# Attention values in two passes instead of three, denominators from a GpSimd sum of p, q/k products dealt out over slots

### Which function is being tuned?

```python
xt = x.reshape(B, C, N).transpose(0, 2, 1)
qkv = (xt @ W_qkv + b_qkv).reshape(B, N, N_HEADS, 3 * D_K)
q, k, v = jnp.split(qkv, 3, axis=-1)
attn = jax.nn.softmax(jnp.einsum('bihd,bjhd->bhij', q, k) * SCALE, axis=-1)
res = jnp.einsum('bhij,bjhd->bihd', attn, v).reshape(B, N, N_HEADS * D_K)
x = (res @ W_out + b_out + xt).transpose(0, 2, 1).reshape(B, C, H, W)
y = relu6(w_guide @ mean(x, axis=(2, 3)))           # the gate
y = relu6(batch_norm(w_fuse @ y))
out = x + y[:, :, None, None]
```

### What does the change do?

The values take two matmuls a step: v_hi and v_lo of a head stand side by side as one stationary operand of 128 columns ("vv"), so p_hi and p_lo each pass once; rows 0 to 63 of ps_o then hold the products with v_hi, rows 64 to 127 those with v_lo. ScalarE copies the lower half to SBUF and VectorE adds it to the upper ("join"), which frees ps_o before the denominators are there. GpSimd adds up a half's eight p_raw (7 additions), ScalarE and GpSimd split the sum, and two matmuls against ones give the denominators on all partitions. VectorE makes all 16 p_lo of a head and the next batch's x_lo; GpSimd normalises six of eight heads; ScalarE adds the gate and issues the loads of x. The q/k products go in parts of two matmuls over the steps, ps_p has two banks and ps_m one; values trail scores by 2 steps instead of 3, and p_hi has 3 buffers instead of 4.

```diff
-LAG = 3
-SCORE_BANKS, HI_BUFS, LO_BUFS, RAW_BUFS = 3, 4, 3, 3
+ADDS = KT - 1
+LAG = 2
+SCORE_BANKS, HI_BUFS, LO_BUFS, RAW_BUFS = 3, 3, 3, 3
...
+QK_PARTS = 6
+QK_EARLY_AT = {11: (0,), 12: (1,), 13: (2,), 14: (3,), 15: (4, 5)}
+QK_AT = {i: (1, i) for i in range(QK_PARTS)}
...
-POOL_LO = (4, 7, 10, 13)
...
+SUM_SPLIT, DEN, RCP = (9, 18), (12, 22), (15, 25)
+BOTTOM, JOIN, NORM, RES = (15, 18), (16, 19), (19, 29), (20, 30)
...
         def _(pool):
...
+            def add(b, g):
+
+                h, u = divmod(g, UNITS)
+                half, kt = divmod(u, KT)
+                pool.wait_ge(p_raw_done, n_step(b, g))
+                if kt > 1:
+                    pool.wait_ge(p_added, n_add(b, add_of(g) - 1))
+                so_far = p_raw[:, (g - 1) % RAW_BUFS, :] if kt == 1 else p_sum[:, half, :]
+                nc.gpsimd.tensor_tensor(out=p_sum[:, half, :], in0=so_far, in1=p_raw[:, g % RAW_BUFS, :],
+                                        op=ALU.add).then_inc(p_added, 1)
+
+            def split_sum(b, h, half):
+                pool.wait_ge(sum_hi_done, n_head_half(b, 2 * h + half))
+                nc.gpsimd.tensor_tensor(out=sum_lo[:, :], in0=p_sum[:, half, :], in1=sum_hi[:, :].bitcast(F32),
+                                        op=ALU.subtract).then_inc(sum_lo_done, 1)
+
+            def normalise(b, h, half, before):
+
+                if h % 2:
+                    pool.wait_ge(*before)
+                pool.wait_ge(join_done, n_head_half(b, 2 * h + half))
+                pool.wait_ge(rcp_in, n_head_half_dma(b, 2 * h + half))
+                nc.gpsimd.tensor_tensor(out=res[rows(h), half, :], in0=res[rows(h), half, :],
+                                        in1=side[rows(h), :], op=ALU.mult).then_inc(norm_done, 1)
...
         def _(act):
...
+                        act.wait_ge(p_lo_done, n_step(b, g - RAW_BUFS))
+                        act.wait_ge(p_added, n_add(b, add_of(g - RAW_BUFS)))
                     nc.scalar.activation(p_raw[:, g % RAW_BUFS, :], ps_s[:, g % SCORE_BANKS, :], ACT.Exp,
                                          scale=SCALE).then_inc(p_raw_done, 1)
...
+                nc.scalar.activation(sum_hi[:, :], p_sum[:, half, :], ACT.Copy).then_inc(sum_hi_done, 1)
...
+                nc.scalar.activation(side[rows(h + 1), :], ps_o[DK:P, half, :], ACT.Copy).then_inc(bottom_done, 1)
...
         def _(dve):
...
+            def split_x(b, j):
+                dve.wait_ge(x_hi_done, n_x(b, j))
+                cols = (slice(None), j % CK, half_cols[j // CK])
+                nc.vector.tensor_tensor(out=x_lo[cols], in0=x_raw[:, :], in1=x_hi[cols].bitcast(F32),
+                                        op=ALU.subtract).then_inc(x_lo_dve, 1)
...
+                nc.vector.tensor_tensor(out=res[rows(h), half, :], in0=ps_o[0:DK, half, :], in1=side[rows(h + 1), :],
+                                        op=ALU.add).then_inc(join_done, 1)
...
         def _(pe):
...
                 to = ps_o[:, half, :]
                 pe.wait_ge(p_hi_done, n_step(b, g))
-                mm(to, v_hi[:, kt, cols], p_hi[:, g % HI_BUFS, :], start=(kt == 0), stop=False)
-                mm(to, v_lo[:, kt, cols], p_hi[:, g % HI_BUFS, :], start=False, stop=False)
...
-                mm(to, v_hi[:, kt, cols], p_lo[:, g % LO_BUFS, :], start=False, stop=(kt == KT - 1)).then_inc(pv_ps, 1)
...
+                mm(to, vv[:, kt, h, :], p_hi[:, g % HI_BUFS, :], start=(kt == 0), stop=False)
+                pe.wait_ge(p_lo_done, n_step(b, g))
+                mm(to, vv[:, kt, h, :], p_lo[:, g % LO_BUFS, :], start=False, stop=(kt == KT - 1)).then_inc(pv_ps, 1)
+
+            def den(b, h, half):
+
+                free(1 - half)
+                pe.wait_ge(sum_lo_done, n_head_half(b, 2 * h + half))
+                mm(ps_p[:, 1 - half, :], ones[:, :], sum_hi[:, :], start=True, stop=False)
+                mm(ps_p[:, 1 - half, :], ones[:, :], sum_lo[:, :], start=False, stop=True).then_inc(den_ps, 1)
```

More of the change, by code:

```diff
@@ new lines @@
+QK_EARLY_AT = {11: (0,), 12: (1,), 13: (2,), 14: (3,), 15: (4, 5)}
+QK_AT = {i: (1, i) for i in range(QK_PARTS)}
+QK_LOW = (2, 1)
+MAX_UNITS = 2 * KT
+MAX_AT = {4 + i: i for i in range(12)}
+MAX_LATE_AT = {i: 12 + i for i in range(4)}
+SHIFT1_AT, SHIFT0_AT = 5, 13
+COPY1_AT, COPY0_AT = 1, 9
+OUT_AT = {(h, u): (*of, m, bank) for h, of in {3: (0, 0), 4: (0, 1), 5: (1, 0), 6: (1, 1)}.items()
+          for m, (u, bank) in enumerate(((7, 0), (8, 1), (9, 0), (10, 1)))}
+OUT_AT |= {(6, u): (2, 0, m, bank) for m, (u, bank) in enumerate(((11, 0), (13, 0), (14, 1), (15, 0)))}
@@ new lines @@
+OUT_AT |= {(7, u): (2, 1, m, 1) for m, u in enumerate((1, 3, 5, 7))}
+TAIL_OUT_AT = {(h, u): (PAIRS - 1, h, m, bank) for h in range(2)
+               for m, (u, bank) in enumerate(((7, 0), (8, 1), (9, 0), (10, 1)))}
+SUM_SPLIT, DEN, RCP = (9, 18), (12, 22), (15, 25)
+BOTTOM, JOIN, NORM, RES = (15, 18), (16, 19), (19, 29), (20, 30)
+X_LOAD_AT = {6: (3, 7, 10, 13), 7: (0, 4, 8, 12)}
+X_AT = {6: (6, 9, 12, 15), 7: (3, 7, 11, 15)}
+GATE_AT = {(2, 3): ("gate1",), (2, 8): ("gate2",)}
+ADD_GATE_AT, STORE_AT, ACC_AT = (9, 10, 11, 12), (10, 11, 12, 13), (1, 2, 3, 4)
@@ L60, in beside, with due @@
+V_PARTS = 2
+def due(table, h, u):
+    return [(h - at // UNITS, half) for half, at in enumerate(table) if at % UNITS == u and h >= at // UNITS]
 def beside(h, u):
     items = []
[L63 to L71, removed]
+    if u in MAX_LATE_AT:
+        items.append(("max", h, MAX_LATE_AT[u]))
+    if u in MAX_AT and h + 1 < HEADS:
+        items.append(("max", h + 1, MAX_AT[u]))
@@ L75, in beside, with whole @@
         items.append(("shift", h + 1, 0))
-    return items
+    if u in QK_AT and h + 1 < HEADS:
+        items.append(("qk", h + 1, *QK_AT[u]))
+    if u in QK_EARLY_AT and h + 2 < HEADS:
+        items += [("qk", h + 2, 0, part) for part in QK_EARLY_AT[u]]
+    if (h, u) in OUT_AT:
+        items.append(("out", *OUT_AT[h, u]))
+    for of, half in due(DEN, h, u):
+        items.append(("den", of, half))
+    return items
+def whole(item):
+    return item[0] == "qk" and item[3] == QK_PARTS - 1
 def tail(h, u):
     items = []
-    if h == 0 and u in TAIL_OUT_AT:
-        items.append(("out", PAIRS - 1, *TAIL_OUT_AT[u]))
+    if (h, u) in TAIL_OUT_AT:
+        items.append(("out", *TAIL_OUT_AT[h, u]))
     if (h, u) in GATE_AT:
@@ L86, in tail, with add_of @@
     return items
[L89 to L99, removed]
+TAIL = [i for h in range(3) for u in range(UNITS) for i in tail(h, u)]
+def add_of(g):
+    h, u = divmod(g, UNITS)
+    half, kt = divmod(u, KT)
+    return (2 * h + half) * ADDS + max(kt, 1) - 1
 def attention_block_kernel(nc, x, w_qkv, b_qkv, w_out, b_out, w_guide, w_fuse, gamma, beta, mean, var, out):
@@ L135, in attention_block_kernel @@
         res_lo = sb("res_lo", [P, TOK], F32R)
-        den_rows = sb("den_rows", [32, HALF])
+        p_sum = sb("p_sum", [P, 2, HALF])
+        sum_hi = sb("sum_hi", [P, HALF], F32R)
+        sum_lo = sb("sum_lo", [P, HALF], F32R)
+        side = sb("side", [P, HALF])
         res = sb("res", [P, 2, HALF])
@@ L318, in copy_q @@
                     sp.wait_ge(score_ps, n_step(b, (h - 1) * UNITS + half * KT + KT - 1))
+                else:
+                    sp.wait_ge(qk_hi_done, n_qk(b, 2 * h + half))
                 sp.dma_start(q_shift[0:DK, half, :].bitcast(F32),
@@ L342, in spread_rcp @@
                 sp.wait_ge(rcp_out, n_head_half_dma(b, i))
-                sp.dma_start(res[rows(h), half, :], rcp_dram[half].partition_broadcast(DK)).then_inc(rcp_in, 16)
+                sp.dma_start(side[rows(h), :], rcp_dram[half].partition_broadcast(DK)).then_inc(rcp_in, 16)
             def store(b, m):
@@ L347, in store, with attention @@
                 sp.dma_start(out_v[b][:, m, :], acc[:, m, :]).then_inc(stored[m], 16)
-            def attention(b, first, end, prev, has_next):
-                chunk = 0
+            def attention(b, first, end, prev):
                 for g in range(first, end):
@@ L359, in attention @@
                             shift_operand(b, item[1], item[2])
-                        if item[0] == "qk":
+                        if whole(item):
                             twice(b, item[1], item[2])
[L362 to L370, removed]
+                    for of, half in due(DEN, h, u):
+                        spread_den(b, of, half)
+                    for of, half in due(RCP, h, u):
+                        spread_rcp(b, of, half)
+                    if prev and h == 2 and u in STORE_AT:
                         store(b - 1, STORE_AT.index(u))
-                    if h == 1 and u in ACC_AT:
+                    if h == 3 and u in ACC_AT:
                         m = ACC_AT.index(u)
@@ L561, in seam @@
                         qk(nb, 0, item[1])
-                    if item[0] == "v":
+                    if item[0] == "v" and item[2] == V_PARTS - 1:
                         v(nb, item[1])
@@ L575, in _ @@
                 for half in range(2):
```

(120 more changed lines are left out.)

485 lines of the change are left out of this document (243 added, 242 removed).

### What did one profiled run look like?

How to read it: one execution, slowest core, us unless ns; L and a number is a source line. 1 busy time by engine, 2 the same in 40 slices (tenths; PEclk the granted TensorE clock), 3 DMA queues, 4 the chain that set the end, 5 groups by cost and what they waited for, 6 DMA issues and landing times.

```text
span 4597.6 us, 72732 instructions
## 1 busy us (share of the span) xinstructions
PE 4454.5 (97%) x18984; PEld 3495.5 (76%) x18984; DVE 3466.6 (75%) x5841; ACT 2945.0 (64%) x5513; POOL 1138.6 (25%) x777
## 2 busy tenths in 40 slices
PE   7999999999999999999999999999999999999998
PEld 6777777777777777777777777777777777777776
DVE  5877877678677776877878777777777777777786
ACT  5766756667566675766757567566675666657565
POOL 2222312223122231222312223122231222312222
PEclk9999999999999999999999999999999999999998
DMA  2112111121111211112111121111212112111121
GB/s 75 44 40 62 39 46 41 40 60 40 53 34 40 59 44 56 28 40 60 42 59 27 39 63 41 59 28 38 62 43 59 29 36 62 41 58 35 32 62 38
DMA packets 179955, 213.09 MB, mean 46 GB/s; under 512 B 95408, under 2 KB 96944, under 8 KB 179504
## 3 DMA queue, kind: packets, MB, share of 16 engines
q1 hardware_dynamic: 179504, 207.74, 17.2%
HBM read 105.40 MB, written 34.08 MB: 30 GB/s over the span
## 4 chain that ended last, share of the span: by engine, by line
PE 80%; DVE 6%; issue 6%; DMA 5%; ACT 1%; POOL 0%; SPq 0%; DVEq 0%; ACTq 0%; POOLq 0%
PE ps_p L842 22%; PE ps_m L875 9%; PE ps_o L918 8%; PE ps_o L925 8%; PE ps_o L919 8%; PE ps_s L902 8%; PE ps_s L903 8%; PE ps_s L842 8%; DMA res<-rcp_dram 3%; DVE top_half L668 2%; DMA rcp_dram<-rcp_sp 2%; DVE p_lo L707 2%; PE ps_p L881 1%; DVE acc L771 1%; DVE k_low L653 1%
## 5 line engine op out<-in xcount | busy, mean ns | idle before, releaser
L668 DVE TENSOR_REDUCE top_half<-ps_m 128x1 f32<-128x512 f32 x2048 | 1383.7, 685 | 450.7 <-PE ps_m L875 438.7
L531 ACT ACTIVATE p_hi<-ps_s 128x512 fp32r<-128x512 f32 x2048 | 1223.6, 597 | 630.0 <-PE ps_s L903 607.4
L451 POOL TENSOR_TENSOR p_lo<-p_raw,p_hi 128x512 fp32r<-128x512 f32 x512 | 781.8, 1527 | 2219.7 <-ACT p_raw L539 2217.0
L539 ACT ACTIVATE p_raw<-ps_s 128x512 f32<-128x512 f32 x2048 | 1218.7, 595 | 20.3 <-DVE p_lo L707 20.3
L707 DVE TENSOR_TENSOR p_lo<-p_raw,p_hi 128x512 fp32r<-128x512 f32 x1536 | 1130.6, 738 | 66.3 <-issue 34.2
L902 PE MATMUL ps_s<-q_both,k_twice 128*128 128x512 f32 x2048 | 831.6, 406 | 51.4 <-issue 50.5
L918 PE MATMUL ps_o<-p_hi,v_hi 128*128 128x512 f32 x2048 | 815.3, 398 | 20.6 <-DVE res L698 20.6
L925 PE MATMUL ps_o<-p_lo,v_hi 128*128 128x512 f32 x2048 | 817.1, 399 | 7.3 <-DVE p_lo L707 7.2
L875 PE MATMUL ps_m<-k_twice,q_both 128*128 128x512 f32 x2048 | 807.5, 402 | 6.4 <-DVE top_half L668 3.6
L903 PE MATMUL ps_s<-q_shift,k_low 65*128 65x512 f32 x2048 | 813.4, 397 | 0.0
L919 PE MATMUL ps_o<-p_hi,v_lo 128*128 128x512 f32 x2048 | 809.9, 395 | 0.0
(11 more groups left out here) (91 smaller groups left out, 4567.1 us busy)
## 6 DMA issues: line engine op xcount, KB each, us to landing
acc<-in_x_dram SPq DMA_DIRECT2D x66, 512.0 KB, 4.8
k_twice<-k_twice SPq DMA_DIRECT2D x256, 128.0 KB, 2.2
q_shift<-q_both SPq DMA_DIRECT2D x256, 128.0 KB
res<-rcp_dram SPq DMA_DIRECT2D x256, 128.0 KB, 3.2
out_dram<-acc SPq DMA_DIRECT2D x64, 512.0 KB, 2.9
x_raw<-in_x_dram SPq DMA_DIRECT2D x120, 256.0 KB, 3.1
q_shift<-top_row SPq DMA_DIRECT2D x256, 2.0 KB
den_sp<-den_rows SPq DMA_DIRECT2D x256, 2.0 KB, 2.0
```

The source lines that it names most:

```text
L451: nc.gpsimd.tensor_tensor(out=p_lo[:, g % LO_BUFS, :], in0=p_raw[:, g % RAW_BUFS, :], in1=p_hi[:, g % HI_BUFS, :].bitcast(F32), op=ALU.sub ...
L531: nc.scalar.activation(p_hi[:, g % HI_BUFS, :], ps_s[:, g % SCORE_BANKS, :], ACT.Exp, scale=SCALE).then_inc(p_hi_done, 1)
L539: nc.scalar.activation(p_raw[:, g % RAW_BUFS, :], ps_s[:, g % SCORE_BANKS, :], ACT.Exp, scale=SCALE).then_inc(p_raw_done, 1)
L668: nc.vector.tensor_reduce(out=top_half[:, h % 2, qt, kh:kh + 1], in_=ps_m[:, i % 2, :], op=ALU.max, axis=AX_X).then_inc(max_done, 1)
```

### How long did it take before?

| | |
|---|---|
| time, median of 3 runs | 4623.86 us (4617.95 to 4632.59) |
| span of the profiled execution, first to last instruction | 4597.6 us |
| TensorE busy | 4454.5 us, 97%, 18984 matmuls |
| VectorE busy | 3466.6 us, 75%, 5841 instructions |
| ScalarE busy | 2945.0 us, 64%, 5513 instructions |
| GpSimd busy | 1138.6 us, 25%, 777 instructions |
| chain that ended last | PE 80%, DVE 6%, issue 6%, DMA 5%, ACT 1% |
| mean granted TensorE clock | 0.990 |

### Did it help?

The edit cost 17.4% of the run time.

The changed kernel takes 5426.43 us (median of 4 runs, 5417.27 to 5433.96) against 4623.85 us before (median of 4): 1.174 times as long, 95% interval 1.172 to 1.176. It is 803 us slower.

The account below looks back on a forecast made before the run. GpSimd's operations and VectorE's subtractions, taking turns, were to bound the kernel: 256 halves × 16.6 = 4250 us, plus 410 seams, 100 start and end, 26 span to median, 70 badly fitting turns; forecast 4850 us, range 4480 to 5010.

Parts of the forecast that it names:

- the matmuls saved would be worth 353 us: TensorE: 128 value matmuls of each batch removed, 32 added for denominators; 1536 × 0.23 = 353 us off by itself.
- the way to 4270 us: Strongest way to the other side: GpSimd and VectorE exclude each other less, TensorE stays the bound; chance of faster 0.26.
- a half of a head costs 16.6 us: GpSimd and VectorE in turn: 9.25 × 1.29 + 8 × 0.55 + 0.2 us; TensorE needs about 13.1 us.
- 70 us in all for turns that fit badly: Estimated allowance over the whole kernel for GpSimd and VectorE turns that fit badly: 70 us.
- 410 for the seams: Some 26 us of each seam, in which TensorE works on v alone: 410 us in all.
- 100 for start and end: Kernel's start and end, since p_lo runs from 63.5 to 4564.3 us before the change: 100 us.
- the sum of the turns: GpSimd's operations, VectorE's p_lo and splits of x added one after another for a half: 16.6 us.
- the 26 us between span and timed median: Added to the forecast for the difference between the profiled span and the timed median: 26 us.

### Why was the prediction right in direction and wrong in size?

Forecast were 4850 us, with a range of 4480 to 5010 us; measured were 5426 us.

The main cause of the loss: GpSimd's two-input operations on SBUF shut VectorE's subtraction p_lo = p_raw - p_hi out, and TensorE's second value pass waits for p_lo. With the same changed kernel, but GpSimd's operations cut from 512 to 4 columns, the time is 4634 us instead of 5426: 792 of the 803 us lost are gone, and p_lo is back from 1101 to 685 ns in the mean. That cut also makes GpSimd itself quicker, so it doesn't show alone that the exclusion is what costs. Two other things do: with the additions replaced by memsets, which kept GpSimd busier than before (3985 us instead of 3525), the kernel was still 365 us faster; and in the changed kernel TensorE waited 428 us and its weight loads 749 us for p_lo, but TensorE 14 us for GpSimd's sums and ScalarE 140 us for its normalisations.

- **That the change makes the kernel slower, and by this mechanism: right.** It was read from one pair of operations in the trace before, a p_lo of 1.78 us that ended 0.54 us after GpSimd's subtraction. After the change 1453 of 2048 p_lo began while GpSimd ran; they took 1270 ns against 686 for the others, and ended 0.55 us after GpSimd's operation in the median. The rule is also in the Trainium skill, page "SBUF — State Buffer", section "SBUF: two separate sides": VectorE shares a pair of ports with GpSimd, and an operation with two SBUF inputs on VectorE and one on GpSimd that reads SBUF get it one at a time, each for its whole length. The traces agree in both halves of it: with GpSimd writing by memsets, overlapped p_lo took 685 ns, and VectorE's reductions from PSUM took 683 ns beside the additions. Adding nothing but the additions to the old kernel cost 417 us and took p_lo on VectorE from 738 to 1105 ns, but this supports the mechanism only in part: ScalarE waited 502 us for the additions there, and TensorE more for GpSimd's own p_lo (159 us) than for VectorE's (38 us).

- **That the matmuls saved would be worth 353 us if GpSimd didn't interfere (the way to 4270 us): wrong.** With GpSimd's operations cut to 4 columns the kernel takes 4634 us, no less than before. VectorE's own queue had grown: all 2048 p_lo instead of 1536, 256 joins of the two halves of ps_o, the splits of x, against six of eight normalisations and the gate's addition given away; it is busy for 3804 us with GpSimd out of the way, 3467 before. In three steps read from that run VectorE works without a pause, 2.1 us a step where TensorE needs 1.6. With VectorE's row maxima cut to half the columns besides, the time fell by 203 us to 4432. The prediction summed VectorE's subtractions alone and never its whole queue. That ps_m, from which the maxima are read, went from two banks to one acts in the same direction; no run parts it from the queue.

- **That a half of a head costs 16.6 us, GpSimd's operations and the p_lo taking turns without a gap, with the rest of VectorE's work hidden beside GpSimd, and 70 us in all for turns that fit badly: the step that failed.** A half took 19.0 us in attention (the span without the start-up and the stretches of v matmuls). The turns were not too small: GpSimd or a p_lo ran for 4096 us in all, 16.0 us a half. The gaps were: within the steps of the batches neither ran for 770 us, 3.0 us a half, where the sum had 70 us in all. For 559 of the 770 us VectorE was at its other work. Of that other work, 2162 us in the steps, only 1603 us lay beside GpSimd's operations; the rest didn't hide. The timelines show how: a p_lo of 2.26 us kept the reduction behind it waiting nearly to its end, and TensorE's value pass with it. VectorE's waits show as busy time, 4775 us instead of 3804. The time outside the steps is the smaller part of the miss: 696 us, where the sum had 410 for the seams and 100 for start and end. (By its own terms the sum of the turns is 16.5 us and not 16.6, which is 18 us in all; and the 26 us between span and timed median are not there, since the profiled run took 5417.3 us for a span of 5415.4.)

- **The lag of two steps was not in the sum.** With three, as before, the changed kernel takes 5441 us, so the lag alone isn't the cause. But ScalarE waited 1073 us for the three buffers of p_hi in that run, where the kernel before had four; a lag of three with four buffers was not run.

- **A smaller term that the sum left out is TensorE's clock.** In the trace after, 433 us are at the lower granted level (0.5 of full speed) against 98 before, while distances above 0.5 us between matmul starts went from 143 to 1553. At half speed TensorE can lose at most half of the 335 us more, 168 us. With GpSimd cut to 4 columns 165 us are at that level, and 721 distances are above 0.5 us. So the low level goes together with the waits; that it only follows from them is argued and not shown, and its share in the 792 us wasn't measured alone.

How the loss goes with the length of GpSimd's operations, in the changed kernel: all seven additions of a half over 512 columns 5426 us, over 256 columns 4993 us, one addition 4863 us, all of GpSimd's operations over 4 columns 4634 us.

What stays open: how the 792 us divide between the exclusion and the time of GpSimd's operations themselves, beyond the 365 us that the memsets gave back; and how much of the last 160 us, from 4432 us down to the 4270 us that the matmuls saved would give, is VectorE's and how much lies in ScalarE's waits. No run parted these. Each of these variants was run once. The differences on which this account rests are all above 200 us, and runs of the kernel before differ by up to 32 us.

### What carries over to other kernels?

Work moved to GpSimd isn't free for VectorE: before doing it, count on VectorE the operations with two SBUF inputs, and add the lengths of GpSimd's operations that read SBUF to VectorE's queue, not to GpSimd's alone. When matmuls are taken off a kernel in which VectorE is 75% busy, sum VectorE's whole queue by step first, since helper operations that replace the matmuls (here a join, a split, more subtractions) land there. An operand that comes from PSUM kept a VectorE operation out of GpSimd's way: the joins, with one operand from PSUM and one from SBUF, took 684 ns in the mean in the changed kernel, where p_lo took 1101.

### What did the runs show of the hardware that was not expected?

Even a tiny operation is shut out: the maximum of two 128x4 tiles in SBUF on VectorE, a two-input operation of 161 ns at least, took 466 ns in the mean in the changed kernel and up to 981. Before, the same 128x4 result was made by a one-input reduction of 128x8; it never took more than 164 ns, though 120 of the 256 began while GpSimd ran. The two lines, after and before (ns min/median/max):

```profile
L785 DVE TENSOR_TENSOR top<-top_half x256: 161/403/981, 50.5 to 5354.5; 128x4 f32<-128x4 f32 x128
```

```profile
L674 DVE TENSOR_REDUCE top<-top_half x256: 160/161/164, 52.1 to 4547.6; 128x4 f32<-128x8 f32 x128
```

And while two-input operations shut each other out, writing alone didn't: memsets of 508 columns on GpSimd, 520 ns each, left p_lo at 685 ns. The times of GpSimd's two-input operations have a fixed part: 512 columns take 1.25 us at least, 256 columns 0.72 us and 4 columns 0.19 us, so the second 256 columns cost 0.53 us and the first 256 cost 0.19 us more.
